# Narrow attentions of a fused decoder: the first head group is copied out by ScalarE, its maxima are read from the copy and subtracted by GpSimd, and the groups go in a new order

## The edit

Who does what for group 0.

Before, group 0 was handled by VectorE alone: maximum from PSUM, then subtraction from PSUM to SBUF. After, ScalarE copies the scores of group 0 from PSUM to SBUF (`copy_scores`), VectorE takes the maximum from that copy, and GpSimd subtracts it in place (`lower` on GpSimd). Groups 2 and 3 stay with VectorE, group 1 keeps its split between VectorE and ScalarE. The order of the groups on VectorE, ScalarE and TensorE goes from 0, 1, 2, 3 to 1, 0, 2, 3. The interleaving of the two slots is a new one on all four engines. GpSimd's preparation of the bias rows stays in front of its first x1.rsqrt, which now comes behind the new steps of a0 in its order.

```diff
--- before.py
+++ after.py
@@ -32,7 +32,6 @@
 NF, FI = 4, 512
 SLOTS = B
 BANKS = 4
-LOWERED = 1
 LENT = 1
 VW = 32
 NEG = -1.0e30
@@ -74,13 +73,14 @@
 
 
 HEADS_DONE = {
-    "dve": ("shifted", "topped", "shifted", "shifted"),
-    "act": ("lowered", *4 * ("probs",), "oraw", "oraw"),
+    "dve": ("topped", "topped", "shifted", "shifted"),
+    "act": ("copied", "lowered", *4 * ("probs",), "oraw", "oraw"),
+    "pool": ("lent_lowered",),
     "pe": (*4 * ("scores",), *4 * ("flipped",), "mixed", "mixed"),
 }
 
 SIGNALS = {
-    "pool": ["rstd0", "rstd1", "rstd2", "time", "otime", "rescale", "last_time", "rescale", "rescale", "rstd4", "gated", "rstd5", "lent3", "rstd6", "base", "rstd7"],
+    "pool": ["rstd0", *attention(0, *HEADS_DONE["pool"]), "rstd1", *attention(1, *HEADS_DONE["pool"]), "rstd2", "time", "otime", "rescale", "last_time", "rescale", "rescale", "rstd4", "gated", *attention(2, *HEADS_DONE["pool"]), "rstd5", "lent3", "rstd6", "base", "rstd7"],
     "act": ["xT0", *attention(0, "q", "v", *HEADS_DONE["act"]), "v1", "oT0", "lks", "lks",
             "xT1", *attention(1, "q", *HEADS_DONE["act"], "oT"), "mlp_act", "lvs", "lvs",
             "xT2", "gexp", "shared_silu", "silu", "silu", "maskT", "square", "sumsT", "time_part", "squared", "otime_in", "scaled",
@@ -118,13 +118,13 @@
 
 
 ORDER = {
-    "pool": "01010100100001011111100101010101",
...
+    "pool": "01010101010010000101111100110101001101",
+    "act": "010010101000010011110011000110001110100101001111011011000100110100110110101001011000010101101000"
...
+    "dve": "010101000011110000101110010011110100010110010100100111011001000101001011011101000111101000111001"
...
+    "pe": "001011000011110000001101100110010101010111001010001101101101010101010011010001111010001101101100"
...
 }
@@ -320,6 +320,14 @@
                     of = var[s][:, :] if k == 4 else mv[k % 2][s][:, 1:2]
                     pool.tensor_tensor(rstd[s][:, :], of, minus_half, ALU.pow).then_inc(ev[f"rstd{k}"][s], 1)
 
+                def lower(a, keys, g):
+
+                    pool.wait_ge(ev[f"copied{a}"][s], nth(n, f"copied{a}", g))
+                    pool.wait_ge(ev[f"topped{a}"][s], nth(n, f"topped{a}", 1 - g))
+                    heads = shifted[s][:, 4 * keys * g:4 * keys * g + 4 * keys].rearrange("p (j t) -> p j t", j=4)
+                    pool.tensor_tensor(heads, heads, top[s][:, 4 * g:4 * g + 4].unsqueeze(2).to_broadcast([128, 4, keys]),
+                                       ALU.subtract).then_inc(ev[f"lent_lowered{a}"][s], 1)
+
                 def time(source, done, src, dst):
                     pool.wait_ge(ev[source][s], nth(n, source))
                     pool.tensor_tensor(sm[s][:, dst], sm[s][:, src], half.to_broadcast([128, src.stop - src.start]), ALU.pow)\
@@ -355,12 +363,15 @@
                     pool.tensor_scalar(heads, heads, gate[s][:, 1:2], None, ALU.mult).then_inc(ev["gated"][s], 1)
 
                 return {
-                    **{f"x{k}.rsqrt": lambda k=k: rsqrt(k) for k in (0, 1, 2)},
+                    "x0.rsqrt": lambda: rsqrt(0), **{f"a0.lower{g}": lambda g=g: lower(0, T, g) for g in (0,)},
+                    "x1.rsqrt": lambda: rsqrt(1), **{f"a1.lower{g}": lambda g=g: lower(1, C, g) for g in (0,)},
+                    "x2.rsqrt": lambda: rsqrt(2),
                     "e.norms": lambda: time("time_in", "time", slice(12, 15), slice(3, 6)),
                     "e.out0": lambda: time("otime_in", "otime", slice(6, 8), slice(9, 11)),
                     "e.step0": lambda: rescale(0),
                     "e.out1": lambda: time("last_in", "last_time", slice(8, 9), slice(11, 12)), "e.step1": lambda: rescale(1), "e.step2": lambda: rescale(2),
-                    "x4.rsqrt": lambda: rsqrt(4), "a2.gate": gate_values, "x5.rsqrt": lambda: rsqrt(5), "l.share1": share_lent, "x6.rsqrt": lambda: rsqrt(6),
+                    "x4.rsqrt": lambda: rsqrt(4), "a2.gate": gate_values, **{f"a2.lower{g}": lambda g=g: lower(2, T, g) for g in (0,)},
+                    "x5.rsqrt": lambda: rsqrt(5), "l.share1": share_lent, "x6.rsqrt": lambda: rsqrt(6),
                     "f.base": base, "x7.rsqrt": lambda: rsqrt(7),
                 }
 
@@ -415,8 +426,18 @@
                                    b[s][2][0:keys, 256:384].rearrange("p (h d) -> p h d", d=HD), ACT.Copy).then_inc(ev[f"v{a}"][s], 1)
 
 
+                def copy_scores(a, keys, g):
+
+                    if g == 0:
+                        act.wait_ge(ev[f"scores{a}"][s], nth(n, f"scores{a}", 0))
+                    else:
+                        act.wait_ge(ev[f"topped{a}"][s], nth(n, f"topped{a}", 0))
+                    act.activation(shifted[s][:, 4 * keys * g:4 * keys * g + 4 * keys], b[s][g][:, 0:4 * keys], ACT.Copy)\
+                        .then_inc(ev[f"copied{a}"][s], 1)
+
+
                 def lower(a, keys, g):
-                    act.wait_ge(ev[f"topped{a}"][s], nth(n, f"topped{a}"))
+                    act.wait_ge(ev[f"topped{a}"][s], nth(n, f"topped{a}", 0))
                     for h in range(4 * g, 4 * g + 4):
                         at = keys * (h % 4)
                         ins = act.activation(shifted[s][:, keys * h:keys * h + keys], b[s][g][:, at:at + keys],
@@ -425,7 +446,7 @@
 
 
                 def exps(a, keys, scale, g):
-                    act.wait_ge(ev[f"flipped{a}"][s], nth(n, f"flipped{a}", g))
+                    act.wait_ge(ev[f"flipped{a}"][s], nth(n, f"flipped{a}", (1, 0, 2, 3)[g]))
                     act.activation(probs[s][0:keys, 4 * T * g:4 * T * g + 4 * T], b[s][g][0:keys, :], ACT.Exp, scale=scale)\
                         .then_inc(ev[f"probs{a}"][s], 1)
 
@@ -437,8 +458,8 @@
 
                 def softmax(a, name, keys, scale):
                     return {
-                        f"{name}.lower": lambda: lower(a, keys, LOWERED),
-                        **{f"{name}.exp{g}": lambda g=g: exps(a, keys, scale, g) for g in range(4)},
+                        f"{name}.copy0": lambda: copy_scores(a, keys, 0), f"{name}.lower": lambda: lower(a, keys, 1),
+                        **{f"{name}.exp{g}": lambda g=g: exps(a, keys, scale, g) for g in (1, 0, 2, 3)},
                     }
 
                 def attend(a, keys, scale):
@@ -656,11 +677,15 @@
 
                 def shift(a, keys, g):
 
-                    dve.wait_ge(ev[f"scores{a}"][s], nth(n, f"scores{a}", g))
                     sc = b[s][g][:, 0:4 * keys].rearrange("p (j t) -> p j t", j=4)
                     largest = top[s][:, 4 * g:4 * g + 4]
-                    if g == LOWERED:
-                        dve.tensor_reduce(largest, sc, AX.X, ALU.max, negate=True).then_inc(ev[f"topped{a}"][s], 1)
+                    if g == 0:
+                        dve.wait_ge(ev[f"copied{a}"][s], nth(n, f"copied{a}", 0))
+                        sc = shifted[s][:, 0:4 * keys].rearrange("p (j t) -> p j t", j=4)
+                    else:
+                        dve.wait_ge(ev[f"scores{a}"][s], nth(n, f"scores{a}", g))
+                    if g < 2:
+                        dve.tensor_reduce(largest, sc, AX.X, ALU.max, negate=(g == 1)).then_inc(ev[f"topped{a}"][s], 1)
                         return
                     link(dve.tensor_reduce(largest, sc, AX.X, ALU.max))
                     dve.tensor_tensor(shifted[s][:, 4 * keys * g:4 * keys * g + 4 * keys].rearrange("p (j t) -> p j t", j=4),
@@ -677,7 +702,7 @@
                         .then_inc(ev[f"onorm{a}"][s], 1)
 
                 def attend(a, keys):
-                    return {**{f"a{a}.shift{g}": lambda g=g: shift(a, keys, g) for g in range(4)},
+                    return {**{f"a{a}.shift{g}": lambda g=g: shift(a, keys, g) for g in (1, 0, 2, 3)},
                             f"a{a}.norm": lambda: o_norm(a)}
 
                 def add_y(made, to, scale, old):
@@ -1025,10 +1050,12 @@
                                   start=(a == 1), stop=True).then_inc(ev[f"scores{a}"][s], 1)
 
                 def flip_scores(a, keys, g):
-                    if g == LOWERED:
+                    if g == 0:
+                        pe.wait_ge(ev[f"lent_lowered{a}"][s], nth(n, f"lent_lowered{a}"))
+                    elif g == 1:
                         pe.wait_ge(ev[f"lowered{a}"][s], nth(n, f"lowered{a}"))
                     else:
-                        pe.wait_ge(ev[f"shifted{a}"][s], nth(n, f"shifted{a}", g - (g > LOWERED)))
+                        pe.wait_ge(ev[f"shifted{a}"][s], nth(n, f"shifted{a}", g - 2))
                     for j in range(4):
                         at = keys * (4 * g + j)
                         last = pe.transpose(b[s][g][0:keys, T * j:T * j + T], shifted[s][:, at:at + keys], ident)
@@ -1071,7 +1098,7 @@
 
                     return {
                         f"a{a}.scores": lambda: scores(a, keys),
-                        **{f"a{a}.flip{g}": lambda g=g: flip_scores(a, keys, g) for g in range(4)},
+                        **{f"a{a}.flip{g}": lambda g=g: flip_scores(a, keys, g) for g in (1, 0, 2, 3)},
```

(12 more changed lines are left out.)

## The program it belongs to

```python
x = x + L0_attn(layernorm(x))            # narrow, 128 keys, ALiBi, causal   -> a0
x = x + L0_xattn(layernorm(x), ctx)      # narrow, 120 keys of the context   -> a1
x = x + L0_ffn(layernorm(x))             # 16 experts, top 2
x = x + L1_attn(layernorm(x))            # narrow, 128 keys, causal, gated   -> a2
x = x + L1_xattn(layernorm(x), ctx)      # wide, 16 heads of 64
x = x + L1_ffn(layernorm(x))             # 4 experts, top 1
# a narrow attention:
scores = einsum('bnhd,bmhd->bhnm', q, k) * scale
out = einsum('bhnm,bmhd->bnhd', softmax(scores, axis=-1), v)
```

## Where the time went without the edit

| | |
|---|---|
| time, median of 3 | 134.26 us (134.06 to 134.3) |
| the profiled execution's own time | 134.37 us |
| its span on the slowest core | 132.6 us (cores: 131.7 to 132.6 us) |
| busy TensorE, VectorE, ScalarE, GpSimd | 115.5, 91.5, 73.4, 26.3 us |
| mean granted TensorE clock | 0.992 to 1.000 |

### Its profile

How to read it: one execution, slowest core, us unless ns; L and a number is a source line. 1 busy time by engine, 2 the same in 40 slices (tenths; PEclk the granted TensorE clock), 3 DMA queues, 4 the chain that set the end, 5 groups by cost and what they waited for, 6 DMA issues and landing times.

```text
span 132.6 us, 2850 instructions; the slowest of 8 cores (131.7 to 132.6 us)
## 1 busy us (share of the span) xinstructions
PE 115.5 (87%) x1067; PEld 87.2 (66%) x1067; DVE 91.5 (69%) x317; ACT 73.4 (55%) x232; POOL 26.3 (20%) x53
## 2 busy tenths in 40 slices
PE   7979789898998999998985889899979889999970
PEld 2353468765765879897961525676958686899960
DVE  3647995589924278999888979993478957544313
ACT  3121885627973699565080316684499999613110
POOL 2305500110001010013635415401102021040101
PEclk9999999999999999999999999999999999999997
DMA  4899999940000000000000000000000000000001
GB/s 125 172 272 238 359 298 322 326 119 9 0 0 5 0 0 0 0 5 0 2 0 0 0 5 0 0 0 0 5 0 2 5 0 2 0 7 0 0 0 40
DMA packets 2702, 7.68 MB, mean 58 GB/s; under 512 B 432, under 2 KB 1696, under 8 KB 2336
## 3 DMA queue, kind: packets, MB, share of 16 engines
q1 hardware_dynamic: 2688, 7.50, 19.8%
HBM read 7.03 MB, written 0.13 MB: 54 GB/s over the span
## 4 chain that ended last, share of the span: by engine, by line
PE 43%; ACT 22%; DVE 17%; issue 7%; DMA 5%; POOL 3%; SPq 1%; POOLq 0%; DVEq 0%; ACTq 0%
ACT big L457 6%; PE banks L1034 5%; DMA const<-c_dram 5%; PE banks L1055 3%; PE banks L1024 3%; PE banks L1177 3%; PE banks L1167 3%; PE banks L1247 3%; PE banks L1218 3%; ACT big L429 2%; ACT big L422 2%; PE banks L1211 2%; DVE big L666 2%; PE banks L1182 2%; DVE top L665 2%
## 5 line engine op out<-in xcount | busy, mean ns | idle before, releaser
L321 POOL TENSOR_TENSOR rstd<-mean_var,powers 128x1 f32<-128x1 f32 x12 | 6.6, 552 | 62.6 <-DVE mean_var L625 62.6
L1034 PE MATMUL banks<-first,big 128*128 128x128 f32 (+1 forms) x96 | 14.0, 280 | 1.9 <-ACT big L422 1.4
L429 ACT ACTIVATE big<-banks 128x512 f32<-128x512 f32 (+1 forms) x24 | 13.7, 605 | 2.7 <-PE banks L1034 2.7
L1034 PEld LDWEIGHTS banks<-first,big 128*128 128x128 f32 (+1 forms) x96 | 10.5, 140 | 6.5 <-ACT big L422 3.1
L927 PE MATMUL banks<-zeros 128*128 128x512 bf16 x35 | 11.1, 441 | 2.7 <-DVE small L808 1.7
L665 DVE TENSOR_REDUCE top<-banks 128x4 f32<-128x512 f32 (+1 forms) x18 | 12.1, 671 | 1.5 <-PE banks L1024 1.5
L666 DVE TENSOR_TENSOR big<-banks,top 128x512 f32<-128x512 f32 (+1 forms) x18 | 12.2, 680 | 0.6
L457 ACT ACTIVATE big<-banks,top 128x120 f32<-128x120 f32 x32 | 11.5, 446 | 1.5 <-DVE top L854 1.5
L457 ACT ACTIVATION_READ_ACCUMULATOR big<-banks,top 128x1 f32 x32 | 9.0, 293 | 0.0
L927 PEld LDWEIGHTS banks<-zeros 128*128 128x128 bf16 x35 | 3.6, 111 | 8.2 <-DVE small L808 2.0
L422 ACT ACTIVATE big<-banks,top 128x128 f32<-128x128 f32 (+1 forms) x24 | 6.8, 378 | 3.8 <-DVE top L663 3.8
(11 more groups left out here) (228 smaller groups left out, 265.8 us busy)
## 6 DMA issues: line engine op xcount, KB each, us to landing
weights<-weights_dram SPq DMA_DIRECT2D x1, 1801.0 KB, 13.3
weights<-weights_dram SPq DMA_DIRECT2D x1, 1410.0 KB, 21.7
weights<-weights_dram SPq DMA_DIRECT2D x2, 512.0 KB, 16.0
weights<-weights_dram SPq DMA_DIRECT2D x1, 768.0 KB, 11.2
weights<-weights_dram SPq DMA_DIRECT2D x1, 449.5 KB, 7.5
row_parts<-dense_part_ SPq DMA_DIRECT2D x3, 112.2 KB, 15.6
weights<-weights_dram SPq DMA_DIRECT2D x1, 259.0 KB, 14.5
weights<-weights_dram SPq DMA_DIRECT2D x1, 256.0 KB, 3.6
```

What stands on the lines that cost most here:

```text
L429: act.activation(probs[s][0:keys, 4 * T * g:4 * T * g + 4 * T], b[s][g][0:keys, :], ACT.Exp, scale=scale)\
L1034: last = pe.transpose(b[s][g][0:keys, T * j:T * j + T], shifted[s][:, at:at + keys], ident)
```

## Measured

Change in run time: -1.5%.

| | before | after |
|---|---|---|
| time, undisturbed runs | 134.27 us (134.06 to 134.3) | 132.16 and 132.22 us |
| ratio, 95% interval | | 0.985 (0.982 to 0.987) |
| the profiled execution's own time | 134.37 us | 132.16 us |
| spans of the eight cores | 131.7 to 132.6 us | 129.3 to 130.4 us |
| busy VectorE, ScalarE, GpSimd | 91.5, 73.4, 26.3 us | 87.4, 77.0, 32.5 us |

The change made the kernel 1.5% faster, about 2.1 us.

What follows compares the result with a forecast made beforehand. VectorE was taken to bound a0, no engine clearly a1 and a2. Gains of 1.0 us in a0, 0.2 in a1 and 0.4 in a2 sum to 1.6 us: 134.26 becomes 132.7 us, 8 times in 10 between 131.4 and 134.4 us.

Steps and rivals of the forecast that it cites:

- VectorE sets the pace in a0: In a0 the chain of waits runs on VectorE alone until ScalarE's lowering at 17.32 us; VectorE busy 9.76 of 10 us.
- no clear limit: In a1 and a2 no engine clearly limits: TensorE busy 9.03 and 9.31 us of 10, VectorE 8.86 and 9.40.
- 4.1 us leave VectorE, six copies go to ScalarE at about 0.6 us, six subtractions to GpSimd at about 1.0 us: Per attention and slot, VectorE loses a 0.69 us subtraction; ScalarE gets a 0.6 us copy, GpSimd a 1.0 us subtraction.
- Of 1.4 us in each attention, 1.0 us is gained in a0, 0.2 us in a1, 0.4 us in a2: In the three narrow attentions, VectorE's freed 1.4 us each turns only partly into gain, 1.6 us in sum.
- The terms of a0 and a1: Predicted gains: 1.0 us of 1.4 in a0, and 0.2 us in a1, where ScalarE and TensorE are nearly full.
- that of a2: Predicted gain in a2: 0.4 us, as ScalarE has more room there but TensorE little.
- the 9.3 that was foreseen: In a1 ScalarE's busy time was to go from 8.10 to about 9.3 us of 10, beside TensorE at 9.03.
- GpSimd's longer subtraction mostly hides: In the narrow attentions, the latency added by group 0's copy and GpSimd's subtraction of about 1.0 us should mostly hide.
- The reason given: Group 1 goes first, so group 0's steps run under ScalarE's 1.15 us of lowering and VectorE's work on group 2.
- The rival that the prediction named: In all six, copies delay exponentials and GpSimd's subtraction delays the first mix: 135.4 us; slower was given 0.21.
- Its other half: In the narrow attentions, ScalarE's copies stand in front of exponentials that TensorE waits for; no separate size or chance given.
- The price put on that rival: 0.3 us lost in each of the six, nothing hidden and no gain left, giving 135.4 us; slower was given 0.21.

## Looking back

### Why the prediction was right

The prediction gave 132.7 us in a range from 131.4 to 134.4 us; the undisturbed runs took 132.2 us. The range also holds the time of the kernel before, 134.3 us, so the time alone tests it weakly, and the steps count for more. **The cause of the gain is VectorE's freed time, one 0.69 us pass less per attention and slot; the new interleaving of the two slots is what lets it be used.** With the new order kept and VectorE again subtracting in group 0, the kernel took 137.1 us, and on the median core the three attentions were together 3.6 us longer than in the changed kernel and 1.5 us longer than before. With everything of the change kept and a pass of 0.67 us that nothing uses put on VectorE in each attention and slot, it took 137.6 us, and they were 2.7 us longer. (Stages are timed here from the first maximum of a0 on, as the median of the eight cores.)

- *VectorE sets the pace in a0.* Right. Before, the chain of waits ran on VectorE up to ScalarE's lowering of slot 1 at 17.32 us; after, it leaves VectorE at 14.38 us, and that lowering comes at 15.71 us. In the new order with the old handling it stays on VectorE for fourteen passes in a row, from 9.68 to 18.90 us. In a1 and a2 the prediction saw no clear limit, and the chain before runs there over TensorE and ScalarE. That VectorE's time counts in them too is shown in the new order alone: the extra pass cost 0.6 us in a1 and 1.0 us in a2. In the old order it wasn't tried, so how the gains of a1 and a2 share out between the freed time and the order stays open.
- *4.1 us leave VectorE, six copies go to ScalarE at about 0.6 us, six subtractions to GpSimd at about 1.0 us.* Right: VectorE 91.5 to 87.4 us, copies of 589 ns, subtractions of 1022 ns. Reading the maxima from the copy cost about the same as from PSUM (676 against 686 ns), so what VectorE saves is the missing subtraction.
- *Of 1.4 us in each attention, 1.0 us is gained in a0, 0.2 us in a1, 0.4 us in a2.* The sum was 1.6 us, and 2.1 us were gained: 1.2 us in a0 (11.78 to 10.56 us), 0.4 us in a1 (18.58 to 18.14) and 0.4 us in a2 (18.81 to 18.40). The terms of a0 and a1 were each too small by 0.2 us; that of a2 came out. ScalarE did fill up in a1, 9.07 us of 10 against the 9.3 that was foreseen, and it didn't cancel the gain.
- *GpSimd's longer subtraction mostly hides.* True of the one that is there: GpSimd's step on group 0 is on no piece of the chain of waits in the three attentions, on any core. The reason given, that it runs under the lowering and the work on group 2, suggested slack, and there is little outside a0. With the subtraction done twice, which makes group 0 ready 1.0 us later, the kernel took 137.7 us; a0 grew by 0.6 us, a1 by 1.5 us and a2 by 1.7 us, and the chain ran over GpSimd in all three. The rival that the prediction named, GpSimd holding back the first mix, is therefore a near miss: it didn't happen with one subtraction of 1.02 us, and it does with two. Its other half, copies that stand in front of exponentials, stayed small: TensorE's weight loads for the mix waited 2.3 us in all for exponentials, against 1.5 us before. The price put on that rival doesn't add up: 0.3 us in each of six passes is 1.8 us, which gives 136.1 us and not 135.4 us.
- *What the prediction left out: the new interleaving has to carry it.* It weighed the freed time against the load of the other engines and said nothing on the order; that the change came with an order made for it was luck for the sum. The order gains nothing alone: with the old handling it is slower than the old order by 0.2 us in a0, 0.4 us in a1 and 0.9 us in a2. From there the new handling gains 1.4, 0.9 and 1.3 us, and the difference is what was measured. Yet the new handling put into the old interleaving (with the groups in the order 1, 0, 2, 3) took 143.5 us, or 148.4 us with each copy just ahead of its lowering. There VectorE waited 14.0 us for copies that ScalarE's queue held behind other work, such as the other slot's exponentials. With early copies TensorE still waited 1.46 us in a1 for the lowering of group 1, now the first group of its queue, and slot 1's scores stood behind it. What the new handling could gain in another order, or with the groups in the order 0, 1, 2, 3, wasn't tried.

The Trainium skill, on its page "Perfetto Trace Analysis", section Optimizing Scalar/DVE Operations, warns that GpSimd and VectorE share an SBUF read port, so that moving work between them might not help. Here it did help, and VectorE's subtraction, which reads PSUM, shows no slowdown: shortest, median and longest in ns, before and after.

```profile
L666 DVE TENSOR_TENSOR big<-banks,top x18: 656/691/692, 11.4 to 88.2; 128x512 f32<-128x512 f32 x12, 128x480 f32<-128x480 f32 x6
L691 DVE TENSOR_TENSOR big<-banks,top x12: 657/692/692, 12.4 to 85.8; 128x512 f32<-128x512 f32 x8, 128x480 f32<-128x480 f32 x4
```

### What to carry to other kernels

Where one engine is busy in nearly all of a stage and another has room, moving a pass gains about what leaves the bound engine (1.2 of 1.4 us in a0); where the other engines are nearly as full, it gains less (0.4 of 1.4 us in a1 and in a2). Count it stage by stage, and time each stage from an event inside the kernel, as the start of the work moved by up to 0.9 us between cores. A moved step is a new entry in an in-order queue, and its place there can cost more than the step (148.4 and 143.5 us against 132.2 us with the same instructions), so plan the order of both engines with it and read the waits for it first. That a step is on no chain says nothing of its slack; doubling it does. And look at what a new order does to TensorE's idle stretches, also in stages that it wasn't made for.

### What the runs showed of the hardware

A wait of TensorE can cost a second time, through its clock. In the expert part, ahead of a2, TensorE sits idle for 1.75 us on every core of the kernel before. In every kernel with the new interleaving on TensorE it sits idle there for 2.06 to 2.14 us: two matmuls on zeros that stood behind the last 16 matmuls of the stage no longer stand there. The granted clock never fell behind the stretch of 1.75 us in the profiled execution before, nor in that of the changed kernel. It did fall behind the longer one on two to four of the eight cores in each of four slower kernels with the new interleaving (the old handling in all three attentions, the old handling in a1 and a2, the extra VectorE pass, GpSimd's subtraction twice). In the one with the old handling in all three, core 0 had 0.66 of full speed over 70 to 75 us, a mean of stretches at its two levels, 1.2 and 2.4 GHz, and core 1 kept full speed. TensorE on the two:

```profile
70.71 3.56 PE L953 MATMUL banks<-zeros 128*128 128x512 bf16 x8 [2.08 <-DVE small L834]
74.10 0.28 PE L982 MATMUL banks<-first,xn 128*128 128x128 f32 x1
```

```profile
70.10 1.90 PE L953 MATMUL banks<-zeros 128*128 128x512 bf16 x8 [2.07 <-DVE small L834]
71.84 0.27 PE L982 MATMUL banks<-first,xn 128*128 128x128 f32 x1
```

Core 0 runs 0.6 us later, and the eight matmuls on zeros, there to fill the wait, took 3.56 us on it against 1.90 us. The first matmul that is needed (L982) so came some 1.6 us later on core 0 than the 0.6 us explain, and so did the pass that adds a2 to the residual. Over these kernels the stretch up to the end of a2 grew by 1.1 to 2.9 us on the cores whose clock fell. As the time is that of the slowest of eight cores, this goes with their being 1.3 to 2.7 us further from the changed kernel in time than their median cores are. The Trainium skill's page "TensorE: Matmul & The Clock Gate", section What's actually happening, says that a gate lets through a share of the clock's pulses by how busy the engine has been of late. The fall on core 0 behind an idle stretch agrees. Why core 1 kept its clock behind a stretch of the same length isn't explained by anything measured here.
